# A four-layer transformer on one core: the second cross attention folded into halves, the last one and its routing made one stage

**Profiler page.** How to read it: one execution, slowest core, us unless ns; L and a number is a source line. 1 busy time by engine, 2 the same in 40 slices (tenths; PEclk the granted TensorE clock), 3 DMA queues, 4 the chain that set the end, 5 groups by cost and what they waited for, 6 DMA issues and landing times. The chain is left out here.

```text
span 3149.9 us, 58131 instructions
## 1 busy us (share of the span) xinstructions
PE 2890.9 (92%) x20825; PEld 2309.4 (73%) x20826; DVE 1708.3 (54%) x4515; ACT 1203.7 (38%) x2278; POOL 508.5 (16%) x820
## 2 busy tenths in 40 slices
PE   7979999999997999899789789999799989977998
PEld 6866666666665888788678656666588877777998
DVE  4546777777775011577666477777322237752111
ACT  1325555555553121454334435445333223322221
POOL 1111121111110000000455401110000011041111
PEclk9989999999998999999789889999899999958999
DMA  3049900000000443100214410000111100035553
GB/s 119 0 172 393 367 2 0 0 0 0 0 0 1 171 148 119 30 17 17 85 63 145 128 40 27 20 20 1 63 54 53 54 19 1 0 145 182 178 176 122
DMA packets 126689, 246.54 MB, mean 78 GB/s; under 512 B 17132, under 2 KB 76908, under 8 KB 120176
## 3 DMA queue, kind: packets, MB, share of 16 engines
q1 hardware_dynamic: 116688, 219.72, 20.2%
q0 software_dynamic: 9888, 25.38, 2.2%
HBM read 149.14 MB, written 97.75 MB: 78 GB/s over the span
## 5 line engine op out<-in xcount | busy, mean ns | idle before, releaser
L507 DVE TENSOR_REDUCE m0hnm<-banks 128x4 f32<-128x1024 f32 x256 | 312.9, 1222 | 173.8 <-PE banks L435 173.7
L534 ACT ACTIVATE m0hpT<-banks 128x1024 f32<-128x1024 f32 x256 | 263.1, 1028 | 356.1 <-PE banks L448 356.1
L435 PE MATMUL banks<-m0hk,m0hq 32*128 32x256 f32 x2048 | 293.3, 404 | 12.1 <-DVE m0hnm L507 11.7
L448 PE MATMUL banks<-m0hq,m0hk 32*128 32x256 f32 x2048 | 292.3, 402 | 1.1 <-ACT m0hpT L534 1.1
L532 ACT ACTIVATE a2hpT<-banks,a2hlow 128x512 f32<-128x512 f32 x256 | 162.2, 684 | 191.1 <-PE banks L448 191.1
L435 PEld LDWEIGHTS banks<-m0hk,m0hq 32*128 32x128 f32 x2048 | 176.5, 186 | 64.5 <-DVE m0hnm L507 33.4
L507 DVE TENSOR_REDUCE a2hnm<-banks 128x4 f32<-128x1024 f32 x128 | 156.6, 1223 | 87.5 <-PE banks L435 87.5
L448 PEld LDWEIGHTS banks<-m0hq,m0hk 32*128 32x128 f32 x2048 | 178.2, 185 | 2.1 <-issue 1.7
L435 PE MATMUL banks<-a2hk,a2hq 32*128 32x256 f32 x1024 | 147.8, 406 | 24.7 <-DVE a2hnm L507 24.6
L3083 PEld LDWEIGHTS banks<-E3xT,E3w 128*128 128x128 f32 x1248 | 147.8, 195 | 2.0
L3083 PE MATMUL banks<-E3xT,E3w 128*128 128x128 f32 x1248 | 147.9, 278 | 0.0
(11 more groups left out here) (479 smaller groups left out, 6430.8 us busy)
## 6 DMA issues: line engine op xcount, KB each, us to landing
E3w<-in_L_ffn_W_dram SPq DMA_DIRECT2D x47, 1024.0 KB, 4.9
slots<-M0pad SPq DMA_DIRECT2D x8, 4290.0 KB, 34.4
slots_x<-M0pad SPq DMA_DIRECT2D x8, 4290.0 KB, 36.4
E0w<-in_L_ffn_fw_dram SPq DMA_DIRECT2D x64, 512.0 KB
E2w<-in_L_ffn_w_dram SPq DMA_DIRECT2D x16, 1024.0 KB
E1xin<-slots SPq DMA_DIRECT2D x71, 130.0 KB
A2routed<-routed SPq DMA_DIRECT2D x16, 512.0 KB
E3xin<-slots_x SPq DMA_DIRECT2D x39, 130.0 KB
```

Source lines behind the costliest of these rows:

```text
L435: ins = pe.matmul(self.scores[:, j, tc], self.q[strip(half, j), u, e, c, chunk(tc)], self.k[strip(half, j), u, e, c], start=True, stop=True)
L448: ins = pe.matmul(self.turned[:, j, kc], self.k[strip(half, j), u2, e2, c2, chunk(kc)], self.q[strip(half, j), u2, e2, c2], start=True, st ...
L507: v.tensor_reduce(self.nm[:, e, :, at:at + 33:32].rearrange("p c g -> p g c"), self.scores, AX.X, ALU.max, negate=True).then_inc(self.nm_r ...
L534: ins = a.activation(dst, self.turned, ACT.Exp)
```

**Timings so far.**

| what | before |
|---|---|
| time, median of 3 runs | 3126.3 us (3125.74 to 3130.65) |
| the profiled execution's own time | 3151.78 us |
| its span | 3149.9 us |
| TensorE matmul busy | 2890.9 us (92%) |
| VectorE busy | 1708.3 us (54%) |
| ScalarE busy | 1203.7 us (38%) |
| GpSimd busy | 508.5 us (16%) |

**Computes.**

```python
# layer 1, cross attention: q and k are compared by circular correlation along the tokens
Q = (ln(x) @ wq), K = (ctx @ wk), V = (ctx @ wv)          # seen per head as [16 features, 256 tokens]
corr = irfft(rfft(Q) * conj(rfft(K)))                     # along the 256 tokens
top_vals, top_idx = top_k(corr, 5); w = softmax(top_vals)
out = sum_i w[i] * V rolled by top_idx[i] (mod 16) features;  x += tanh(g) * out @ wo

# layer 3, cross attention: linear attention
q, k = elu(heads(ln(x) @ Wq + bq)) + 1, elu(heads(ctx @ Wk + bk)) + 1;  v = heads(ctx @ Wv + bv)
S = k^T q;  out = (v S) / (sum(q * k) + 1e-6);  x += tanh(g) * (out @ Wo + bo)

# layer 3, feed-forward: one of 8 experts for each token
flat = ln(x);  logits = flat @ Wr;  top1, weight = the best expert and its softmax against the second
y = gelu(flat @ W1[top1]) @ W2[top1];  x += tanh(g) * weight * y
```

**Change tried.** In layer 1's cross attention the transform is done on halves: GpSimd forms the sum and the difference of the two 128-token halves (`fold_x`, `fold_c`), and each of them is multiplied by a 128x128 matrix for the even and for the odd frequencies (`halved`). `dft()` on the host makes the matrices so and orders the frequencies of the inverse alike. The correlation goes to two banks and is taken by ScalarE half by half, VectorE's statistics and normalisation of a later batch are moved within the body, and the loads at the stage's start are waited for one by one.

```diff
         def _(sp):
-            for t, n in ((dft_f, "dft_f"), (dft_g, "dft_g"), (wq, "L1_xattn_wq"), (wk, "L1_xattn_wk"),
-                         (wv, "L1_xattn_wv"), (wo, "L1_xattn_wo")):
+            cv = w["ctx_1024"].rearrange("b (c p) d -> b p c d", p=P)
+            sp.dma_start(dft_f[:], w["dft_f"]).then_inc(f_in, 16)
+            sp.dma_start(ctx_in[:], cv[0]).then_inc(c_in, 16)
+            load_weight(sp, wo[:], w["L1_xattn_wo"], wo_in)
+            for t, n in ((wq, "L1_xattn_wq"), (wk, "L1_xattn_wk"), (wv, "L1_xattn_wv"), (dft_g, "dft_g")):
                 load_weight(sp, t[:], w[n], w_in)
-            sp.dma_start(rot[:], w["rot"]).then_inc(w_in, 16)
-            sp.dma_start(own[:], w["own"]).then_inc(w_in, 16)
-            sp.dma_start(inner[:], w["inner"]).then_inc(w_in, 16)
-            cv = w["ctx_1024"].rearrange("b (c p) d -> b p c d", p=P)
-            sp.dma_start(ctx_in[:], cv[0]).then_inc(c_in, 16)
+            for t, n in ((inner, "inner"), (rot, "rot"), (own, "own")):
+                sp.dma_start(t[:], w[n]).then_inc(s_in, 16)
             with sp.Fori(1, B) as b:
+                sp.wait_ge(cs_rdy, b)
                 sp.wait_ge(cw_mm, b)
                 sp.dma_start(ctx_in[:], cv[bass.ds(b, 1)].rearrange("b p c d -> p (b c) d")).then_inc(c_in, 16)
...
+            def halves(dst, src):
+                g.tensor_tensor(dst[:, 0], src[:, 0], src[:, 1], ALU.add)
+                return g.tensor_tensor(dst[:, 1], src[:, 0], src[:, 1], ALU.subtract)
+            def fold_x(b):
+                g.wait_ge(xn_rdy, b + 1)
+                if not (isinstance(b, int) and b == 0):
+                    g.wait_ge(fx_mm, b)
+                halves(xs, xn).then_inc(xs_rdy, 1)
+            def fold_c(b):
+                g.wait_ge(c_in, 16 * b + 16)
+                if not (isinstance(b, int) and b == 0):
+                    g.wait_ge(fc_mm, b)
+                halves(cs, ctx_in).then_inc(cs_rdy, 1)
             norm(0)
+            fold_x(0)
+            fold_c(0)
             norm(1)
+            fold_x(1)
+            fold_c(1)
             def body(b, one, two):
                 if two:
                     norm(b + 2)
+                    fold_x(b + 2)
+                    fold_c(b + 2)
             trailing(g, body)
...
             def body(b, one, two):
                 ch.start(EACH * b + 3 - (0 if one else 1))
-                v.wait_ge(co_rdy, b + 1)
-                v.memset(env.scrap[:], 0.0)
                 for c in range(C):
+                    v.wait_ge(co_rdy, 2 * b + c + 1)
+                    v.memset(absorb[:, c:c + 1], 0.0)
                     ins = v.max(top[:, c], corr[:, c, 0:S])
                 ch.link(ins)
                 v.tensor_scalar(nmax[:], top[:, :, 0], -1.0, None, ALU.mult).then_inc(mx_rdy, 1)
@@ -1355,6 +1387,8 @@
                 for c in range(C):
                     ins = v.match_replace(rep[:, c], top[:, c], corr[:, c], BIG)
                 ch.link(ins)
+                if two:
+                    stats(b + 2)
                 v.wait_ge(ex_rdy, b + 1)
                 for c in range(C):
                     ins = v.scalar_tensor_tensor(ex[:, c], rep[:, c, 0:S], BIG, ex[:, c], ALU.is_ge, ALU.mult,
@@ -1375,7 +1409,7 @@
                                           mix[:, c].unsqueeze(1).broadcast_to([P, 8, KD]), ALU.mult)
                 ins.then_inc(blk_rdy, 1)
                 if two:
-                    stats(b + 2)
+                    apply(b + 2)
                 v.wait_ge(blkT_mm, b + 1)
                 for c in range(C):
@@ -1384,8 +1418,6 @@
                 ins.then_inc(mixT_rdy, 1)
                 if one:
                     first(b + 1)
-                if two:
-                    apply(b + 2)
                 v.wait_ge(o_mm, b + 1)
                 v.scalar_tensor_tensor(env.x[:, b], bank(7), env.tg[:, 1:2], env.x[:, b], ALU.mult, ALU.add).then_inc(x_rdy, 1)
                 if two:
@@ -1400,6 +1432,8 @@
...
-                copy(vw_mm, b + 1, vw[:], 6, vw_rdy)
-                a.wait_ge(co_mm, b + 1)
-                a.activation(corr[:, :, 0:S], bank(4), ACT.Copy).then_inc(co_rdy, 1)
-            a.wait_ge(w_in, 16 * loads)
+                copy(vw_mm, b + 1, vw[:], 5, vw_rdy)
+                for c in range(C):
+                    a.wait_ge(co_mm, 2 * b + c + 1)
+                    a.activation(corr[:, c, 0:S], co_bank(c), ACT.Copy).then_inc(co_rdy, 1)
...
+            def halved(j, src):
+                for m in range(C):
+                    for e in range(2):
+                        last = pe.matmul(bank(j)[:, m].rearrange("p (r e j) -> p r e j", r=2, e=2)[:, :, e], src[:, e, chunk(m)],
+                                         dft_f[:, e].rearrange("p (r j) -> p r j", r=2), start=True, stop=True)
+                return last
             def front(b):
-                pe.wait_ge(xn_rdy, b + 1)
-                product(pe, lambda m: bank(0)[:, m], lambda k, m: xn[:, k, chunk(m)],
-                        lambda k: dft_f[:, k]).then_inc(fx_mm, 1)
+                at_first = isinstance(b, int) and b == 0
+                pe.wait_ge(xs_rdy, b + 1)
+                if at_first:
+                    pe.wait_ge(f_in, 16)
+                halved(0, xs).then_inc(fx_mm, 1)
+                pe.wait_ge(cs_rdy, b + 1)
+                halved(1, cs).then_inc(fc_mm, 1)
                 pe.wait_ge(c_in, 16 * b + 16)
-                product(pe, lambda m: bank(1)[:, m], lambda k, m: ctx_in[:, k, chunk(m)],
-                        lambda k: dft_f[:, k]).then_inc(fc_mm, 1)
+                if at_first:
+                    pe.wait_ge(wo_in, 16)
+                else:
+                    pe.wait_ge(vw_rdy, b)
                 product(pe, lambda m: bank(5)[:, m], lambda k, m: ctx_in[:, k, chunk(m)],
                         lambda k: wo[:, k]).then_inc(cw_mm, 1)
+                if at_first:
+                    pe.wait_ge(w_in, 16 * 4)
                 pe.wait_ge(fx_rdy, b + 1)
                 product(pe, lambda m: bank(2)[:, m], lambda k, m: fx[:, k, chunk(m)],
                         lambda k: wq[:, k]).then_inc(fq_mm, 1)
@@ -1457,15 +1506,16 @@
             def values(b):
                 pe.wait_ge(cw_rdy, b + 1)
-                product(pe, lambda m: bank(6)[:, m], lambda k, m: wv[:, k, chunk(m)],
+                product(pe, lambda m: bank(5)[:, m], lambda k, m: wv[:, k, chunk(m)],
                         lambda k: cw[:, k]).then_inc(vw_mm, 1)
             def correlate(b):
                 pe.wait_ge(sp0_rdy, b + 1)
-                product(pe, lambda m: bank(4)[:, m], lambda k, m: sp_[:, k, chunk(m)],
-                        lambda k: dft_g[:, k]).then_inc(co_mm, 1)
-            pe.wait_ge(w_in, 16 * loads)
+                for m in range(C):
+                    for k in range(C):
+                        last = pe.matmul(co_bank(m), sp_[:, k, chunk(m)], dft_g[:, k], start=(k == 0), stop=(k == C - 1))
+                    last.then_inc(co_mm, 1)
             front(0)
             values(0)
             correlate(0)
@@ -1489,7 +1539,7 @@
```

```diff
+        def root(g, b):
+            g.wait_ge(mv_rdy, b + 1)
+            if b >= 2:
+                g.wait_ge(xf_rdy, b - 1)
+            g.tensor_tensor(rstd[:, b % 2], mv[:, C * b:C * b + C, 1], env.eps5[:], ALU.add).then_inc(var_rdy, 1)
+            g.wait_ge(var_rdy, b + 1)
+            g.tensor_tensor(rstd[:, b % 2], rstd[:, b % 2], env.mhalf[:, 0:C], ALU.pow).then_inc(root_rdy, 1)
+            g.wait_ge(root_rdy, b + 1)
+            for c in range(C):
+                n = C * b + c
+                g.tensor_copy(side[:, n, 1:2], rstd[:, b % 2, c:c + 1])
+                last = g.tensor_scalar(shift[:, b % 2, c:c + 1], mv[:, n, 0:1], rstd[:, b % 2, c:c + 1], -1.0, ALU.mult, ALU.mult)
+            last.then_inc(rstd_rdy, 1)
...
+        def normalise(a, b):
+            a.wait_ge(rstd_rdy, b + 1)
+            for c in range(C):
+                last = a.activation(xf[:, b % 2, c], env.x[:, b, c], ACT.Identity, scale=rstd[:, b % 2, c:c + 1],
+                                    bias=shift[:, b % 2, c:c + 1])
+            last.then_inc(xf_rdy, 1)
+        def rows_turned(a, b, turned):
+            a.wait_ge(xl_mm, b + 1)
+            if b >= 2:
+                a.wait_ge(lg_mm, b - 1)
+            a.activation(xl[:, b % 2], turned, ACT.Copy).then_inc(xl_rdy, 1)
+        def take_logits(a, b, turned):
+            a.wait_ge(lg_mm, b + 1)
+            a.activation(lg[:, C * b:C * b + C], turned[:, 0, 0:C * E].rearrange("p (c e) -> p c e", e=E), ACT.Copy).then_inc(lg_rdy, 1)
...
+        def rows_of(a, b):
+            a.wait_ge(side_rdy, group_of[b] + 1)
+            for n in range(C * b, C * b + C):
                 if n >= RING:
                     a.wait_ge(sent[n % RING], 16 * (n // RING))
                 a.activation(ring[:, n % RING, 0:D], env.x[:, n // C, n % C], ACT.Copy)
-            def aside(n):
...
+        def turn(pe, b, turned):
+            pe.wait_ge(xf_rdy, b + 1)
```

(277 more changed lines are left out.)

836 lines of the change are left out of this document (336 added, 500 removed).

**Outcome.** Faster: a run takes 1.5% less time than it did.

The changed kernel takes 3078.09 us (median of 4 runs, 3077.46 to 3085.13) where the kernel before takes 3126.02 us: a ratio of 0.9853, 95% interval 0.9836 to 0.987. The forecast was 3064 us, with a range of 3036 to 3098 us: the gain is 48 us where 62 were expected.

The account below looks back on a forecast made before the run. TensorE was taken to bound both changed stretches, layer 1's cross attention and layer 3's attention with routing. Products, start, routing and attention summed as 3126 - 16 - 4 - 56 + 14 = 3064 us, range 3036 to 3098 us.

Parts of the forecast that it names:

- The routing stretch: Layer 3, between attention and first tile: 92 us shrinks to about 36, a gain of 56 us.
- What the attention pays: Layer 3's attention takes on about 30 us of TensorE's work, about half taken up by existing waits: 14 us lost.
- Layer 1's products: Layer 1's cross attention: halving two products' columns saves about 1.0 us a batch, 16 us in all.
- GpSimd's folds lie off the path: Layer 1's cross attention: GpSimd's sums and differences of halves cost no time; no term in the sum.
- VectorE would keep up with the shorter period: Layer 1's cross attention: VectorE's reordered chain follows TensorE's shorter batches; no term in the sum.
- an unlikely way to a slower kernel: Ring of waits grows 16 slots over 4 us each, folds slow VectorE in layer 1: about 3140 us; slower, chance 0.03.
- Layer 1's start: Start of layer 1's cross attention: waiting for the loads one by one gives some 4 us.

Follow-up runs that it names:

- the joined last layer alone: The changed kernel with layer 1's cross attention and transform matrices put back from the kernel before: 3086.88 us, ratio 0.988, against 3125.76 us for the kernel before.

**Why the prediction was right in direction and 14 us too hopeful.**

- **The routing stretch.** The forecast was that the 92 us between layer 3's attention and its first tile become 36 us, 15 to the last placing and 21 behind it. It is 36.3 us, 14 and 22. This is the main cause of the gain: moving the routing of three of four groups into the attention's slots takes 55.8 us away, because in its own stretch TensorE worked only 58 of 92 us, at a granted clock of 0.51. With the joined last layer alone the kernel takes 3086.9 us, 38.9 less than before, of 48 in all.
- **What the attention pays.** The forecast counted 30 us more of TensorE's work there, half of it taken up by waits, so 14 us. The block is 14.3 us longer up to its last addition (189.2 to 203.5 us), but the agreement is in part luck: TensorE's busy time grew by 21.7 us (166.9 to 188.6) and not by 30, and a third of that, not half, went into waits that existed. TensorE's wait for ScalarE's copy before the last product fell from 7.7 to 3.7 us in all, that for VectorE's masked matrix from 5.1 us to nothing.
- **What was left out of it.** The forecast had no term for the attention block's end: 7.5 us pass between the last addition and the second block, 0.9 before. GpSimd still issues four scatters there, and the barrier waits for them. With those four moved into the second block the gap is 0.7 us and the attention 204.3 us instead of 211.0.
- **Layer 1's products.** The forecast was 1.0 us less a batch, as a product of 128 columns was put at 1.2 us against 1.72. It costs 0.89 us. The estimate rested on 64 records that take 9.59 us at the head of the tiles, where the granted clock was 0.50 for three microseconds and 0.65 for the next three; further on 32 records take 3.57 us, 0.11 each, the pace of 0.89 for eight. So the gain was sized too low, at 1.0 us where TensorE's work falls by 1.7 us a batch, yet from the first batch to the last none of it reached the time: the first and the last transform of `x` begin 217.4 us apart before, 217.9 us after. Only the last batch, with no fold beside its products, gained its 1.7 us.
- **The step that failed: "GpSimd's folds lie off the path".** The folds are the sums and differences of halves that GpSimd makes for TensorE's halved products; the forecast also took it that VectorE would keep up with the shorter period. GpSimd has time enough for them, but it makes them while VectorE multiplies the spectra, and both then wait for each other: VectorE's five instructions take 3.9 us instead of 2.2, and TensorE's correlation waits for them. The forecast did name this, VectorE slowed by the folds, but only as one part of an unlikely way to a slower kernel, and gave it no price in the sum. With the folds left out (TensorE multiplying the unfolded halves) the kernel takes 3052.9 us and layer 1's period is 13.00 us instead of 14.44; with the same folds made after those instructions, by one more wait, it takes 3058.4 us with the same period. So 20 us of the change were lost to this overlap, more than the whole shortfall of 14.
- **Layer 1's start.** Waiting for the loads one by one was put at 4 us. The first transform begins 4.4 us after the stage's first load instead of 11.9, so it gave 7.5 us. With 2.2 us from the last transform of `x` to the stage's end (28.2 to 26.0), less the 0.4 us that the batches between took longer, this is layer 1's 9.2 us.

The sum that was forecast (layer 1's products, its start, the routing, the attention), -16 - 4 - 56 + 14, came out as 0 - 9 - 56 + 21, with what layer 1 gained at its two ends in the second term, and the tiles took 2.6 us less. About half of that lies in their first 64 records (8.33 against 9.59 us), where the granted clock came back sooner: 1.00 from the fourth microsecond on, where it had been 0.65; what makes the rest shorter was not tried.

**What to carry to other kernels.**

Work that is handed to an idle engine is only off the path if it doesn't touch what the busy engine needs: lay the two engines' timelines side by side at the hour in which the work will run, and put GpSimd's two-input instructions where VectorE waits or reads PSUM. A stage that keeps TensorE on short products with waits between them can be worth dissolving into the slots of a stage that fills it, even where the slots grow: here 56 us went and 21 came back. And before a barrier ask which engine ends last, down to the issue of its DMAs.

**What the runs showed of the hardware.**

- VectorE's product of two SBUF tensors (128x256, float32) and GpSimd's sum of the same size alternate instruction by instruction: 0.42 us becomes 0.94, and GpSimd's 0.72 becomes 0.90 to 1.18. With the folds made later, VectorE's instructions with one input in SBUF, a maximum (0.42 us) and the addition that reads PSUM (0.75 us), took as long beside a fold as alone.
- The same shows in small in the last layer, where GpSimd's copy of one element a partition takes 0.18 us, and 0.89 to 1.40 us in places where VectorE's largest two-input instruction (1024 elements a partition, 1.22 us) runs beside it.

The windows of the kernel before at the head of the tiles (stretch, length, busy us by engine, granted clock, DMA share, GB/s) show why a price must be read together with its clock:

```profile
2856.00:2859.00 3.00, 3.00 (x16) 3.00 (x16) 1.16 (x3) 0.00 (x0) 0.00 (x0) 0.50 0.38 94
2859.00:2862.00 3.00, 3.00 (x20) 3.00 (x20) 0.00 (x0) 0.60 (x1) 0.00 (x0) 0.65 0.00 0
2862.00:2866.00 4.00, 4.00 (x38) 3.98 (x37) 0.02 (x1) 1.43 (x3) 0.00 (x0) 1.00 0.60 233
```

TensorE is busy all through and gets 16 records done in the first three microseconds, at half its clock, behind a stretch in which it waited, and 38 in the last four at full clock.
